# Loading x and storing the result in pairs of tiles with 4 KB a partition, in a graph network layer with residual LayerNorm

## The chip, the cores and the metric

One core of a Trainium2 chip. The metric is the device time of one execution, in microseconds, as the median of repeated runs. The kernel is written in Bass: each engine (TensorE, called PE; VectorE, DVE; ScalarE, ACT; GpSimd, POOL; SyncE, SP, which issues nearly all DMAs) has its own instruction stream, and all order between engines is made with semaphores that the program waits on and increments.

## What is computed

x has 50000 rows of 128 float32 numbers, and there are 25000 edges with 128 attributes each.

```python
sums = segment_sum(edge_attr, src, num_segments=50000)
v_e  = sums / maximum(cnt, 1)[:, None]            # mean of the attributes of a node's edges
out  = concatenate([x, v_e, u[batch]], axis=1)    # batch is all zeros
for W, b, g, bt in ((W0, b0, g0, bt0), (W1, b1, g1, bt1), (W2, b2, g2, bt2)):
    out = relu(out @ W.T + b)
    out = (out - mean(out, 0)) * rsqrt(var(out, 0) + 1e-5) * g + bt
result = layernorm(x + out, axis=-1, eps=1e-5)
```

The three batch norms need a mean and a variance over all 50000 rows, so the network runs in passes over the whole of h, which stays in SBUF. x is read twice: for the first layer, and for the residual sum at the end.

## The kernel before

A tile (a "half" in the code) is 512 rows of x: 4 rows for each of 128 partitions, 2 KB a partition, 256 KB. Two tiles make a group of 1024 rows in which partition p owns 8 rows that lie together in memory, 4 KB: tile s = 0 of the group takes the first four of each partition's rows, tile s = 1 the last four. There are NBF = 48 full groups, so NHF = 96 full tiles, and a last group of PL = 106 partitions, which gives tiles 96 and 97: NH = 98. h holds 96 tiles of 512 columns; in it the kernel keeps all s = 0 tiles first and all s = 1 tiles behind them (function half_of, line 279). Tiles 96 and 97 live in another buffer.

The stages:

- The edge stage. 25 blocks of 8 x 128 edges. For each block PE and DVE rank the edges of a node, PE projects their attributes (er buffers, 512 KB a block, 4 KB a partition), and POOL scatters the projected rows into a table in HBM by indirect DMAs, 196 of them (line 577). SP clears the table with DMAs ahead of that (clear, line 373). Beside this, PE transposes and projects XH = 58 of the x tiles: load_px (line 407) fills a ring of four xr buffers, transpose_x (line 1146) reads them, and project_x leaves the result in h. Blocks 3 to 24 take two tiles each (2(b - 3) and the next), and the tiles that are left, 43 to 57, follow in a loop behind the last block (line 1216). SP's stream for a block is feed (line 434): the clearing of a piece of table, one x tile, the edges of block b + 4, the other x tile.
- The gather stage. For each tile in the order of the list `order` (line 78), the table's rows are loaded back, divided by the counts and added to the projected x. 40 tiles get their x projected here, 58 have it in h already. The table loads wait until every scatter has landed (line 478) and until all 58 projections are done (line 486).
- Two middle layers: matmul, relu, statistics; no DMA.
- The last stage, one step for each tile q. ACT normalises the tile of h (line 796, semaphore y_ready), PE adds x to it by a matmul with the identity (line 1335) and transposes y into the same PSUM bank (line 1343); where q % 4 is 3, PE only transposes (line 1341) and DVE adds x (line 1058). DVE takes the LayerNorm statistics (line 1071), POOL and ACT turn them into a scale and a shift, and ACT (even q, line 810) or DVE (odd q, line 1085) apply them. The x tile of step q is loaded into the place of h tile q - 6 once that has been normalised, and the result is stored from there.

SP's stream of the last stage is move (line 530): at each q, load_x2 for tile q + AHEAD = q + 6, which waits for y_ready >= q + 1, and then the store of tile q - BEHIND = q - 7, which waits until that one has been applied. PE's matmul at q waits for x2_in of that tile, for the PSUM bank of q - 8, and then for y_ready. An engine's instructions run in order, and SP's issues wait in line likewise.

Of the kernel before, what the change touches and what calls it, by code (L numbers as in the profile page):

```python
# [7 lines left out]
def gnn_resnorm_kernel(nc, x, src, edge_attr, u, W0, b0, W1, b1, W2, b2, g0, bt0, g1, bt1, g2, bt2, table, out):  # L8
# [36 lines left out]
    HT = 4  # L45
    HC = HT * P
    NH = 2 * NB
    NHF = 2 * NBF
# [9 lines left out]
    ZB = (0,) + tuple(range(8, P // 2 + 1, 4))  # L58
    NZ = 2 * (len(ZB) - 1)
    EPS = 1e-5  # L60
    BEHIND = 7
    AHEAD = 6
    PART = 76
    BANKS = 8
    PER = 4
# [9 lines left out]
    MORE = 10  # L75
    XH = NBF + MORE
    NX = NH - XH
    order, xs, pj = [], 0, 0
    for j in range(NH):
        if (2 * xs * (NH - 1) + NX - 1) // (2 * (NX - 1)) == j:  # L80
            order.append((2 * xs if xs < NBF - MORE else NHF + xs - (NBF - MORE), xs, None))
            xs += 1
        else:
            k = pj * MORE // XH
            more = (pj + 1) * MORE // XH > k
            order.append((2 * (NBF - MORE + k) if more else 2 * (pj - k) + 1, None, pj))
            pj += 1
    xat = [j for j, o in enumerate(order) if o[1] is not None]
    KEPT = 6
# [12 lines left out]
    o_full = out[0:NBF * BN, :].rearrange("(g p s i) f -> p s g (i f)", p=P, s=2, i=HT)  # L102
    o_last = out[NBF * BN:N, :].rearrange("(p s i) f -> p s (i f)", s=2, i=HT)
# [7 lines left out]
    with ctx:  # L111
# [35 lines left out]
        ps = ctx.enter_context(nc.psum_tensor("ps", [P, 8, 512], fp32))  # L147
# [56 lines left out]
        h = sb("h", [P, NHF * HC])  # L204
# [17 lines left out]
        px_in = [sem(f"px_in{i}") for i in range(4)]  # L222
# [40 lines left out]
        def wait(eng, s, n):  # L263

            if not (isinstance(n, int) and n <= 0):
                eng.wait_ge(s, n)

        def np_(q):
            return PL if isinstance(q, int) and q >= NHF else P

        def hcol(q):

            if isinstance(q, int) and q >= NHF:
                return h_last[:, (q - NHF) * HT * PL:(q - NHF + 1) * HT * PL]
            return h[:, bass.ds(q * HC, HC)] if not isinstance(q, int) else h[:, q * HC:(q + 1) * HC]

        def half_of(t):
            return t if t >= NHF else t // 2 + t % 2 * NBF  # L280

        def px_half(i):

            return i + NBF if not isinstance(i, int) or i < NBF else i - MORE

        def px_bank(i):

# [8 lines left out]
        def zcol(q):  # L296


            if isinstance(q, int):
                if q < AHEAD:  # L300
                    return xr[:, q, :] if q < PER else tabr[:, q - PER, 0:HC]
                return h[:, (q - AHEAD) * HC:(q - AHEAD + 1) * HC]
            return h[:, bass.ds((q - AHEAD) * HC, HC)]

        def x2_there(eng, q, s):

            eng.wait_ge(x2_in[s], 16 * (q // BANKS + 1) if isinstance(q, int) else 2 * (q - s) + 16)

        def halves(eng, step, peel=1, per=PER):

# [21 lines left out]
        def dve_adds(s):  # L332

            return s % PER == 3
# [57 lines left out]
        def _(sp):  # L392
# [12 lines left out]
                    sp.dma_start(er[:, r, :], e_full[:, cols]).then_inc(e_in[r], 16)  # L405

            def load_px(i, s):
                wait(sp, px_T, i - 3)
                if isinstance(i, int):
                    sp.dma_start(xr[:, s, :], x_full[:, px_half(i) // NBF, px_half(i) % NBF, :]).then_inc(px_in[s], 16)  # L410
                else:
                    sp.dma_start(xr[:, s, :], x_full[:, 1, bass.ds(i, 1), :]).then_inc(px_in[s], 16)

            def pieces(a, z):
                for c in range(a + 1, z + 1):
# [37 lines left out]
            def load_x(n):  # L453
                if n < NX:
                    wait(sp, xT_done, n - 1)
                    t, s = order[xat[n]][0], n % 2
                    if t >= NHF:
                        sp.dma_start(xr[0:PL, s, :], x_last[:, t - NHF, :]).then_inc(x_in[s], 16)
                    else:
                        sp.dma_start(xr[:, s, :], x_full[:, 0, t // 2, :]).then_inc(x_in[s], 16)  # L460

            def load_table(j):
                if j < NH:
# [41 lines left out]

            def rows_of(full, last, q, k):
                if isinstance(q, int):
                    return last[:, q % 2, :] if q >= NHF else full[:, q // NBF, q % NBF, :]
                return full[:, k, bass.ds(q - k * NBF, 1), :]
# [12 lines left out]
            sp.wait_ge(mz_done, NH)  # L522
            sp.wait_ge(add_done, XH)
            for q in range(PER):
                load_x2(q, q)
            sp.wait_ge(w12T_done, 1)
            for q in range(PER, AHEAD):
                load_x2(q, q)

            def move(q, s, k=None):  # L530
                if not (isinstance(q, int) and q + AHEAD >= NH):
                    load_x2(q + AHEAD, (s + AHEAD) % BANKS, k)
                if not (isinstance(q, int) and q < BEHIND):
                    store(q - BEHIND, (s - BEHIND) % PER, k)

            for k in range(2):
                for q in range(k * NBF, k * NBF + 2 * BANKS):
                    move(q, q % BANKS)
                with sp.Fori(k * NBF // BANKS + 2, (k + 1) * NBF // BANKS - 1) as it:
                    for s in range(BANKS):  # L540
                        move(it * BANKS + s, s, k)
                for q in range((k + 1) * NBF - BANKS, (k + 1) * NBF):
                    move(q, q % BANKS)
            for q in range(NHF, NH + BEHIND):
                if q < NH:
                    move(q, q % BANKS)
                else:
                    store(q - BEHIND, (q - BEHIND) % PER)
            for s in range(PER):
                sp.wait_ge(out_w[s], 16 * len(range(s, NH, PER)))  # L550


        @block.gpsimd
        def _(pool):
# [47 lines left out]
            def add0(t, p):  # L602
                pool.wait_ge(z_out, p + 1)
                pool.sem_inc(turn, 1)
                v = hcol(half_of(t))
# [52 lines left out]
        def _(act):  # L658
# [80 lines left out]
            def relu_x(j):  # L739
                act.wait_ge(mz_done, j + 1)  # L740
                t = order[j][0]
                nc.scalar.activation(hcol(half_of(t)), ps[:, 4 + j % PER, 0:HT * np_(t)], ACT.Relu, bias=bias[:, 0:1]).then_inc(hx_ready, 1)

            def take_z(j, p):
                act.wait_ge(mz_done, j + 1)
# [2 lines left out]

            def relu_p(t, p):
                act.wait_ge(add_done, p + 1)  # L750
                v = hcol(half_of(t))
# [79 lines left out]
        def _(dve):  # L831
# [175 lines left out]

            def stat0(j):
                t, n, p = order[j]
                stat(0, half_of(t), done[0], hp_ready if n is None else hx_ready, (p if n is None else n) + 1)  # L1010
                done[0] += 1

            dve.wait_ge(px_Mc, XH)
# [93 lines left out]
        def _(pe):  # L1107
# [265 lines left out]
```

## Time and profile before

| | |
|---|---|
| median of 3 runs | 827.3 us (826.48 to 827.96) |
| the profiled execution | 829.36 us, of which the span from first to last instruction is 827.2 us |
| mean granted PE clock | 0.952 |
| busy in the span | PE 748.0, DVE 676.8, ACT 531.7, POOL 343.8 us |
| moved by DMA | 155.54 MB, mean 188 GB/s |

The stages by the profile's time: edges from 0 to about 287 us, gather to about 465, the two middle layers to about 645, and the last stage to the end. All times in the rows below are microseconds from the span's start unless marked ns. A "DMA share" is the mean busy share of the 16 DMA engines, so one engine at work for the whole of a stretch counts 0.06. Durations of PE instructions overlap somewhat where they follow each other.

### The profile page before, as it was taken

How to read it: one execution, taken by the hardware profiler on the slowest of the kernel's cores; microseconds unless marked ns; L12 is line 12 of the kernel's file. 1: busy time of each engine (PE TensorE's matmuls, PEld its weight loads, DVE VectorE, ACT ScalarE, POOL GpSimd, SP SyncE). 2: the span in 40 equal slices, each digit the busy share in tenths (PEclk: the TensorE clock that was granted, in tenths of full speed). 3: DMA queues.
4: the chain of work that ended last, by engine and by line, in shares of the span. 5: the costliest groups of instructions: out<-in, count | busy, mean ns of one | idle time of the engine just before them, and what ended most of it. 6: DMA issues, size and time to landing. Idle time of an engine off the chain costs nothing. (4 is left out here: it accounts for less than half of the span.)

```text
span 827.2 us, 17239 instructions
## 1 busy us (share of the span) xinstructions
PE 748.0 (90%) x4008; PEld 523.8 (63%) x4008; DVE 676.8 (82%) x2329; ACT 531.7 (64%) x985; POOL 343.8 (42%) x679
## 2 busy tenths in 40 slices
PE   5895999999999499999998799989999899999980
PEld 3574888888888378888886444434444566666650
DVE  7764888898985079999998788886888699999992
ACT  2232555555456347777764588866778599999992
POOL 1665677767777624444443100000000154554541
PEclk9887999999999789999998899998999999999996
DMA  8999788887536477777754300000000399999972
GB/s 282 324 307 299 227 285 255 265 251 242 153 103 187 127 235 236 221 233 223 233 175 144 109 0 0 0 0 0 0 0 0 104 308 323 320 331 322 321 272 104
DMA packets 71326, 155.54 MB, mean 188 GB/s; under 512 B 10470, under 2 KB 11454, under 8 KB 71284
## 3 DMA queue, kind: packets, MB, share of 16 engines
q1 hardware_dynamic: 65012, 142.14, 54.5%
q0 software_dynamic: 6272, 12.91, 4.8%
q8 instruction: 17, 0.28, 0.1%
q14 instruction: 25, 0.20, 0.1%
HBM read 90.32 MB, written 64.39 MB: 187 GB/s over the span
## 5 line engine op out<-in xcount | busy, mean ns | idle before, releaser
L577 POOL DMA_INDIRECT edge_table<-rows,posI x196 | 188.9, 964 | 93.8 <-issue 63.3
L994 DVE BATCH_NORM_STATS2 stats<-h (+1 forms) x288 | 195.3, 690 | 32.3 <-ACT h L785 31.6
L1320 PE MATMUL ps<-h,oneh 128*128 (+1 forms) x384 | 170.5, 606 | 7.4 <-DVE oneh L1039 7.4
L785 ACT ACTIVATE h<-ps,bias 128x512 f32 (+1 forms) x192 | 131.9, 687 | 41.8 <-PE ps L1320 35.0
L868 DVE CUSTOM_DVE_ANT_0 junk<-ohh,ps 128x392 bf16<-128x392 bf16 x196 | 109.7, 559 | 47.1 <-PE ps L1175 46.0
L1320 PEld LDWEIGHTS ps<-h,oneh 128*128 128x128 f32 x384 | 74.3, 195 | 99.9 <-issue 95.9
L606 POOL TENSOR_TENSOR h<-h,xr 128x512 f32<-128x512 f32 x58 | 73.8, 1273 | 104.2 <-ACT xr L747 90.2
L1343 PEld LDWEIGHTS ps<-ident,stage 128*128 128x128 f32 (+1 forms) x592 | 76.7, 193 | 44.2 <-ACT stage L796 25.2
L623 POOL TENSOR_TENSOR oneh<-oneh 128x8 f32<-128x8 f32 (+1 forms) x49 | 10.2, 209 | 197.4 <-DVE oneh L1071 190.8
L1343 PE MATMUL ps<-ident,stage 128*128 128x128 f32 (+1 forms) x592 | 81.2, 281 | 2.5 <-ACT stage L796 2.4
L1335 PE MATMUL ps<-h,ident 128*128 (+2 forms) x138 | 72.9, 610 | 9.1 <-ACT h L810 6.9
L796 ACT ACTIVATE stage<-h,bn_c,bn_a 128x512 f32 (+1 forms) x96 | 74.2, 802 | 6.5 <-PE ps L1343 5.7
L1175 PE MATMUL ps<-ohh,before 128*128 128x392 bf16 x196 | 67.0, 342 | 5.9 <-DVE ohl L863 5.7
L684 ACT ACTIVATE rows<-ps 128x512 f32<-128x512 f32 x48 | 28.7, 598 | 64.7 <-PE ps L1141 63.6
L810 ACT ACTIVATE h<-ps,oneh 128x128 f32 (+2 forms) x184 | 68.1, 446 | 3.2 <-POOL oneh L641 3.2
L986 DVE SCALAR_TENSOR_TENSOR oneh<-lo_row,tabr,ps 128x128 f32<-128x128 f32 (+1 forms) x172 | 47.4, 340 | 27.8 <-DMA tabr<-edge_table 22.3
L1071 DVE BATCH_NORM_STATS2 oneh<-ps 128x6 f32<-128x128 f32 (+1 forms) x296 | 63.1, 275 | 5.5 <-PE ps L1343 5.5
L862 DVE TENSOR_SCALAR ohh<-hi_row,hiF 128x392 bf16<-128x392 f16 x196 | 67.1, 342 | 0.4
L1178 PE MATMUL ps<-ohh,ohl 128*128 128x392 bf16 x196 | 66.8, 341 | 0.0
L1167 PE MATMUL ps<-ohh,notbefore 128*128 128x392 bf16 x196 | 66.6, 340 | 0.1
L1141 PEld LDWEIGHTS ps<-W0bT,stage 128*128 128x128 f32 x392 | 60.0, 201 | 6.9 <-issue 1.2
L1141 PE MATMUL ps<-W0bT,stage 128*128 128x128 f32 x392 | 62.7, 284 | 0.0
(162 smaller groups left out, 1337.4 us busy)
## 6 DMA issues: line engine op xcount, KB each, us to landing
xr<-in_x SPq DMA_DIRECT2D x100, 256.0 KB, 5.7
h<-in_x SPq DMA_DIRECT2D x90, 256.0 KB, 4.0
out<-h SPq DMA_DIRECT2D x90, 256.0 KB, 4.3
edge_table<-zero SPq DMA_DIRECT2D x28, 790.1 KB, 11.3
tabr<-edge_table SPq DMA_DIRECT2D x65, 258.0 KB, 3.2
er<-in_edge_attr SPq DMA_DIRECT2D x24, 512.0 KB, 5.3
h<-edge_table SPq DMA_DIRECT2D x33, 258.0 KB, 3.3
edge_table<-zero SPq DMA_DIRECT2D x2, 1580.2 KB, 13.1
```

The source lines that it names most:

```text
L577: pool.indirect_dma_start(out=table[:, :], out_offset=bass.IndirectOffsetOnAxis(ap=posI[0:tp(t), t:t + 1], axis=0), in_=rows[0:tp(t), b % ...
L606: nc.gpsimd.tensor_tensor(v, v, zbuf, ALU.add).then_inc(add_done, 1)
L785: nc.scalar.activation(hcol(q), ps[:, s, 0:HT * pn], ACT.Relu, bias=bias[:, l:l + 1]).then_inc(hr[l], 1)
L796: nc.scalar.activation(stage[:, s % 2, 0:HT * pn], hcol(q), ACT.Identity, bias=bn_c[:, 2:3], scale=bn_a[:, 2:3]).then_inc(y_ready, 1)
L810: last = nc.scalar.activation(zcol(q)[0:pn, c], ps[0:pn, s, c], ACT.Identity, bias=lnm[0:pn, r, 4, i:i + 1], scale=lnm[0:pn, r, 3, i:i + 1])
L862: nc.vector.tensor_scalar(ohh[0:p, r, :], hi_row[0:p, :], sc(hiF), None, ALU.is_equal)
L868: nc.vector.tensor_tensor_reduce(out=junk[0:p, i % 2, :], in0=ohh[0:p, i % 4, :], in1=ps[0:p, i % 2, 0:NT], scale=1.0, scalar=0.0, op0=ALU ...
L994: nc.vector.bn_stats(dst, hcol(q)).then_inc(stl[l], 1)
L1141: last = nc.tensor.matmul(ps[0:p, 5, i * D:(i + 1) * D], stage[:, 0, i * P:i * P + p], W0bT[:], start=True, stop=True)
L1320: nc.tensor.matmul(ps[:, s, 0:HT * pn], WS, hcol(q), start=True, stop=True).then_inc(mm[l], 1)
L1335: nc.tensor.matmul(ps[0:pn, s, :], ident[0:pn, 0:pn], zcol(q)[0:pn, :], start=True, stop=False, skip_group_check=True)
L1343: last = nc.tensor.matmul(dst, y, ident[:], start=False, stop=j == HT - 1, skip_group_check=True)
```

## The change

Tiles keep their natural order in h: tile t lies at place t, and half_of is gone. The 58 tiles projected in the edge stage are now tiles 38 to 95 (before: the s = 1 tiles of all groups and the s = 0 tiles of the last ten), and `order` names tiles accordingly; the pattern of tiles with and without x in it stays. x of the edge stage is loaded by one DMA for two tiles, into two neighbouring xr buffers, when both are free. In the last stage x is loaded and the result stored by one DMA for two tiles: 512 KB, 4 KB a partition, which are the 8 rows that a partition owns. The load of tiles q + 6 and q + 7 waits for y_ready >= q + 2, and both tiles share one semaphore. The store of a pair waits until both have been applied, and trails by 8 instead of 7. Tiles 96 and 97 are one transfer of 106 rows of 4 KB where they were two of 106 rows of 2 KB. x in the gather stage is still loaded tile by tile. No compute instruction is added, removed or resized.

```diff
-    BEHIND = 7
+    BEHIND = 8
...
-            order.append((2 * xs if xs < NBF - MORE else NHF + xs - (NBF - MORE), xs, None))
+            order.append((xs if xs < NBF - MORE else NHF + xs - (NBF - MORE), xs, None))
...
-            k = pj * MORE // XH
-            more = (pj + 1) * MORE // XH > k
-            order.append((2 * (NBF - MORE + k) if more else 2 * (pj - k) + 1, None, pj))
+            order.append((NBF - MORE + pj, None, pj))
...
+    x_pair = x[0:NBF * BN, :].rearrange("(g p i) f -> p g (i f)", p=P, i=BI)
+    x_end = x[NBF * BN:N, :].rearrange("(p i) f -> p (i f)", i=BI)
...
         def x2_there(eng, q, s):
-            eng.wait_ge(x2_in[s], 16 * (q // BANKS + 1) if isinstance(q, int) else 2 * (q - s) + 16)
+            eng.wait_ge(x2_in[s // 2], 16 * (q // BANKS + 1) if isinstance(q, int) else 2 * (q - s) + 16)
...
             def load_px(i, s):
-                wait(sp, px_T, i - 3)
-                if isinstance(i, int):
-                    sp.dma_start(xr[:, s, :], x_full[:, px_half(i) // NBF, px_half(i) % NBF, :]).then_inc(px_in[s], 16)
-                else:
-                    sp.dma_start(xr[:, s, :], x_full[:, 1, bass.ds(i, 1), :]).then_inc(px_in[s], 16)
+                if s % 2 == 0:
+                    wait(sp, px_T, i - 2)
+                    k = (i + NBF - MORE) // 2
+                    v = x_pair[:, k, :] if isinstance(i, int) else x_pair[:, bass.ds(k, 1), :]
+                    sp.dma_start(xr[:, s:s + 2, :].rearrange("p a c -> p (a c)"), v).then_inc(px_in[s // 2], 16)
...
             def load_x2(q, s, k=None):
-                wait(sp, y_ready, q - AHEAD + 1)
-                if dve_adds(s) and not (isinstance(q, int) and q < BANKS):
-                    sp.wait_ge(res_ready, (q - 11) // PER + 1)
-                sp.dma_start(zcol(q)[0:np_(q), :], rows_of(x_full, x_last, q, k)).then_inc(x2_in[s], 16)
+                wait(sp, y_ready, q - AHEAD + 2)
+                if dve_adds(s + 1) and not (isinstance(q, int) and q < BANKS):
+                    sp.wait_ge(res_ready, (q - 10) // PER + 1)
+                sp.dma_start(zcols(q, 2)[0:np_(q), :], rows_of(x_pair, x_end, q, k)).then_inc(x2_in[s // 2], 16)
             def store(q, s, k=None):
-                applied(sp, (q, s % 2))
-                sp.dma_start(rows_of(o_full, o_last, q, k), zcol(q)[0:np_(q), :]).then_inc(out_w[s], 16)
+                applied(sp, (q, 0))
+                applied(sp, (q + 1, 1))
+                sp.dma_start(rows_of(o_pair, o_end, q, k), zcols(q, 2)[0:np_(q), :]).then_inc(out_w[s // 2], 16)
...
+            for q in range(0, 2 * BANKS, 2):
+                move(q, q % BANKS)
...
             def transpose_x(i, s):
-                pe.wait_ge(px_in[s], 16 * (i // PER + 1) if isinstance(i, int) else 4 * (i - s) + 16)
+                pe.wait_ge(px_in[s // 2], 16 * (i // PER + 1) if isinstance(i, int) else 4 * (i - s) + 16)
```

## Rows read from the trace of the kernel before

**Rows 1.** A window of 20 us in the last stage, with the columns.
```profile
core 0: us, PE busy (x) PEld busy (x) DVE busy (x) ACT busy (x) POOL busy (x), PEclk, DMA share, GB/s
680.00:700.00 20.00, 18.88 (x103) 12.85 (x104) 19.62 (x85) 19.41 (x44) 9.70 (x48) 1.00 0.96 331
```

**Rows 2.** Waits from 660 to 800 us: DVE's largest (total, times, longest).
```profile
DVE h L1085 <- DVE h L1058: 1.5, 9, 0.2
```

**Rows 3.** Landing times of x loads (L516) issued from 740 to 780 us.
```profile
DMA to landing us min/median/max: 3.3/4.0/5.2
```

**Rows 4.** Timeline of SP, 780 to 800 us: issues of x loads.
```profile
782.89 0.35 SPq L516 DMA_DIRECT2D h<-in_x  x1
...
794.04 0.28 SPq L516 DMA_DIRECT2D h<-in_x  x1
...
794.99 0.33 SPq L516 DMA_DIRECT2D h<-in_x  x1
```

**Rows 5.** Timeline of PE and DVE, 786 to 827 us: tile 88.
```profile
789.73 1.13 PE L1335 MATMUL ps<-h,ident 128*128 128x512 f32 x2 [0.21 <-ACT h L810]
...
790.94 1.16 PE L1343 MATMUL ps<-ident,stage 128*128 128x128 f32 x8
...
793.72 0.84 DVE L1071 BATCH_NORM_STATS2 oneh<-ps 128x6 f32<-128x128 f32 x4
```

**Rows 6.** Timeline of 786 to 827 us: tiles 96 and 97, the end.
```profile
802.64 1.11 PE L1335 MATMUL ps<-h,ident 106*106 106x512 f32 x2 [0.20 <-ACT h L810]
...
806.50 1.08 PE L1335 MATMUL ps<-h,ident 106*106 106x512 f32 x2 [1.63 <-DMA h<-in_x]
...
808.50 1.36 DVE L1085 TENSOR_SCALAR h<-ps,oneh 128x128 f32<-128x128 f32 x4 [0.97 <-PE ps L1343]
...
814.33 1.50 ACT L810 ACTIVATE h<-ps,oneh 106x128 f32<-106x128 f32 x4 [0.65 <-POOL oneh L641]
```

**Rows 7.** A window of 2 us near the span's end, columns as in Rows 1.
```profile
822.00:824.00 2.00, 0.00 (x0) 0.00 (x0) 0.00 (x0) 0.00 (x0) 0.00 (x0) 0.50 0.13 51
```

**Rows 8.** Timeline of SP in the first 70 us: x loads.
```profile
24.72 9.45 SPq L410 DMA_DIRECT2D xr<-in_x  x4
...
56.44 2.93 SPq L410 DMA_DIRECT2D xr<-in_x  x1
```

**Rows 9.** Timelines of PE and POOL, 20 to 92 us: tile 1, PE's stall, POOL's.
```profile
50.97 0.60 PE L1150 MATMUL ps<-ident,xr 128*128 128x128 f32 x4
...
73.58 1.11 PE L1150 MATMUL ps<-ident,xr 128*128 128x128 f32 x4 [8.28 <-DMA xr<-in_x]
...
85.31 0.96 POOL L577 DMA_INDIRECT edge_table<-rows,posI  x1 [7.68 <-DVE posI L892]
```

**Rows 10.** A window of 10 us in the edge stage, columns as in Rows 1.
```profile
50.00:60.00 10.00, 9.91 (x68) 7.73 (x67) 8.25 (x39) 5.07 (x10) 6.69 (x7) 1.00 1.00 301
```

**Rows 11.** Waits of POOL from 200 to 286 us (total, times, longest): this one alone.
```profile
POOL edge_table L577 <- issue: 20.7, 68, 0.3
```

**Rows 12.** Timeline of 255 to 302 us: the end of the edge stage.
```profile
268.70 0.42 PEld L1150 LDWEIGHTS ps<-ident,xr 128*128 128x128 f32 x4 [0.42 <-DMA xr<-in_x]
...
270.06 0.60 PE L1150 MATMUL ps<-ident,xr 128*128 128x128 f32 x4
...
271.36 0.60 PE L1150 MATMUL ps<-ident,xr 128*128 128x128 f32 x4
...
274.60 0.80 SPq L460 DMA_DIRECT2D xr<-in_x  x2
...
284.26 1.01 PE L1260 MATMUL ps<-xr,pick 126*128 126x512 bf16 x2 [4.54 <-DMA rr<-rsplit]
287.36 1.77 SPq L466 DMA_DIRECT2D tabr<-edge_table  x4
...
290.19 2.16 DVE L986 SCALAR_TENSOR_TENSOR oneh<-lo_row,tabr,ps 128x128 f32<-128x128 f32 x8 [22.31 <-DMA tabr<-edge_table]
```

**Rows 13.** Landing times of edge loads (L405, 512 KB, 4 KB a partition), 90 to 250 us.
```profile
DMA to landing us min/median/max: 3.7/4.0/4.1
```

More of the change, by code:

```diff
@@ L101, in gnn_resnorm_kernel @@
     x_last = x[NBF * BN:N, :].rearrange("(p s i) f -> p s (i f)", s=2, i=HT)
-    o_full = out[0:NBF * BN, :].rearrange("(g p s i) f -> p s g (i f)", p=P, s=2, i=HT)
-    o_last = out[NBF * BN:N, :].rearrange("(p s i) f -> p s (i f)", s=2, i=HT)
+    x_pair = x[0:NBF * BN, :].rearrange("(g p i) f -> p g (i f)", p=P, i=BI)
+    x_end = x[NBF * BN:N, :].rearrange("(p i) f -> p (i f)", i=BI)
+    o_pair = out[0:NBF * BN, :].rearrange("(g p i) f -> p g (i f)", p=P, i=BI)
+    o_end = out[NBF * BN:N, :].rearrange("(p i) f -> p (i f)", i=BI)
     e_full = edge_attr[0:ETF * P, :].rearrange("(p t) f -> p (t f)", p=P)
@@ L275, in hcol @@
             return h[:, bass.ds(q * HC, HC)] if not isinstance(q, int) else h[:, q * HC:(q + 1) * HC]
-        def half_of(t):
-            return t if t >= NHF else t // 2 + t % 2 * NBF
         def px_half(i):
-            return i + NBF if not isinstance(i, int) or i < NBF else i - MORE
+            return i + NBF - MORE
         def px_bank(i):
@@ L296, in zcol, with zcols @@
         def zcol(q):
+            return zcols(q, 1)
+        def zcols(q, n):
             if isinstance(q, int):
+                if q < PER:
+                    return xr[:, q:q + n, :].rearrange("p a c -> p (a c)")
                 if q < AHEAD:
-                    return xr[:, q, :] if q < PER else tabr[:, q - PER, 0:HC]
-                return h[:, (q - AHEAD) * HC:(q - AHEAD + 1) * HC]
-            return h[:, bass.ds((q - AHEAD) * HC, HC)]
+                    return tabr[:, 0:2, :].rearrange("p a c -> p (a c)")[:, (q - PER) * HC:(q - PER + n) * HC]
+                return h[:, (q - AHEAD) * HC:(q - AHEAD + n) * HC]
+            return h[:, bass.ds((q - AHEAD) * HC, n * HC)]
         def x2_there(eng, q, s):
-            eng.wait_ge(x2_in[s], 16 * (q // BANKS + 1) if isinstance(q, int) else 2 * (q - s) + 16)
+            eng.wait_ge(x2_in[s // 2], 16 * (q // BANKS + 1) if isinstance(q, int) else 2 * (q - s) + 16)
         def halves(eng, step, peel=1, per=PER):
@@ L459, in load_x @@
                     else:
-                        sp.dma_start(xr[:, s, :], x_full[:, 0, t // 2, :]).then_inc(x_in[s], 16)
+                        sp.dma_start(xr[:, s, :], x_full[:, t % 2, t // 2, :]).then_inc(x_in[s], 16)
             def load_table(j):
@@ L507, in rows_of @@
                 if isinstance(q, int):
-                    return last[:, q % 2, :] if q >= NHF else full[:, q // NBF, q % NBF, :]
-                return full[:, k, bass.ds(q - k * NBF, 1), :]
+                    return last if q >= NHF else full[:, q // 2, :]
+                return full[:, bass.ds(k, 1), :]
             def load_x2(q, s, k=None):
-                wait(sp, y_ready, q - AHEAD + 1)
-                if dve_adds(s) and not (isinstance(q, int) and q < BANKS):
-                    sp.wait_ge(res_ready, (q - 11) // PER + 1)
-                sp.dma_start(zcol(q)[0:np_(q), :], rows_of(x_full, x_last, q, k)).then_inc(x2_in[s], 16)
+                wait(sp, y_ready, q - AHEAD + 2)
+                if dve_adds(s + 1) and not (isinstance(q, int) and q < BANKS):
+                    sp.wait_ge(res_ready, (q - 10) // PER + 1)
+                sp.dma_start(zcols(q, 2)[0:np_(q), :], rows_of(x_pair, x_end, q, k)).then_inc(x2_in[s // 2], 16)
             def store(q, s, k=None):
-                applied(sp, (q, s % 2))
-                sp.dma_start(rows_of(o_full, o_last, q, k), zcol(q)[0:np_(q), :]).then_inc(out_w[s], 16)
+                applied(sp, (q, 0))
+                applied(sp, (q + 1, 1))
+                sp.dma_start(rows_of(o_pair, o_end, q, k), zcols(q, 2)[0:np_(q), :]).then_inc(out_w[s // 2], 16)
             sp.wait_ge(mz_done, NH)
             sp.wait_ge(add_done, XH)
-            for q in range(PER):
+            for q in range(0, PER, 2):
                 load_x2(q, q)
             sp.wait_ge(w12T_done, 1)
-            for q in range(PER, AHEAD):
+            for q in range(PER, AHEAD, 2):
                 load_x2(q, q)
@@ L531, in move @@
                 if not (isinstance(q, int) and q + AHEAD >= NH):
-                    load_x2(q + AHEAD, (s + AHEAD) % BANKS, k)
+                    load_x2(q + AHEAD, (s + AHEAD) % BANKS, k if k is None else k + AHEAD // 2)
                 if not (isinstance(q, int) and q < BEHIND):
[L534 to L544, printed above, removed]
+                    store(q - BEHIND, (s - BEHIND) % BANKS, k if k is None else k - BEHIND // 2)
+            for q in range(0, 2 * BANKS, 2):
+                move(q, q % BANKS)
+            with sp.Fori(2, NHF // BANKS - 1) as it:
+                for s in range(0, BANKS, 2):
+                    move(it * BANKS + s, s, it * PER + s // 2)
+            for q in range(NHF - BANKS, NH + BEHIND, 2):
                 if q < NH:
@@ L547, in _ @@
                 else:
-                    store(q - BEHIND, (q - BEHIND) % PER)
+                    store(q - BEHIND, (q - BEHIND) % BANKS)
             for s in range(PER):
-                sp.wait_ge(out_w[s], 16 * len(range(s, NH, PER)))
+                sp.wait_ge(out_w[s], 16 * len(range(s, NH // 2, PER)))
         @block.gpsimd
@@ L604, in add0 @@
                 pool.sem_inc(turn, 1)
-                v = hcol(half_of(t))
+                v = hcol(t)
                 nc.gpsimd.tensor_tensor(v, v, zbuf, ALU.add).then_inc(add_done, 1)
@@ L741, in relu_x @@
                 t = order[j][0]
-                nc.scalar.activation(hcol(half_of(t)), ps[:, 4 + j % PER, 0:HT * np_(t)], ACT.Relu, bias=bias[:, 0:1]).then_inc(hx_ready, 1)
+                nc.scalar.activation(hcol(t), ps[:, 4 + j % PER, 0:HT * np_(t)], ACT.Relu, bias=bias[:, 0:1]).then_inc(hx_ready, 1)
             def take_z(j, p):
@@ L750, in relu_p @@
                 act.wait_ge(add_done, p + 1)
-                v = hcol(half_of(t))
+                v = hcol(t)
                 nc.scalar.activation(v, v, ACT.Relu, bias=bias[:, 0:1]).then_inc(hp_ready, 1)
@@ L1009, in stat0 @@
                 t, n, p = order[j]
-                stat(0, half_of(t), done[0], hp_ready if n is None else hx_ready, (p if n is None else n) + 1)
+                stat(0, t, done[0], hp_ready if n is None else hx_ready, (p if n is None else n) + 1)
                 done[0] += 1
```

## The prediction, made before the changed kernel was run

> **What bounds the kernel now.** I read the slices of busy time first, to see which stages move data at all; then windows and waits of the two stages that the change touches; then the timelines where a stage begins and ends, because a stage bound by an engine can still end on a transfer.
>
> The last stage looks like a DMA stage: the DMA engines are busy for 0.96 of the time at 331 GB/s. But DVE is busy for 19.62 of 20 us, ACT for 19.41 [rows 1]. The waits settle it: in 140 us the largest entry of DVE is 1.5 us in all, for its own results, and none is for a transfer [rows 2]. From 660 us to about 803 DVE is the bound and the DMA just keeps up; x lands in a median of 4.0 us, at most 5.2 [rows 3].
>
> The end of that stage is another matter. Tile 97's x is issued at 794.99, and PE waits for it until 806.50 [rows 4, 6]: 11.4 us where the others take 4. Behind the last apply (814.33 to 815.83 [rows 6]) nothing is busy, and the DMA share is 0.13 at 51 GB/s [rows 7]. 0.13 is two of 16 engines. So the transfers of 106 partitions run on two engines at 51 / 2 = 25.5 GB/s each, and the two last tiles, 2 x 217 KB, take 434 / 51 = 8.5 us either way. The Trainium skill's DMA: Bandwidth & Descriptors, "Why a DMA increments its semaphore by 16 and not by 1", has the rule: a DMA takes the largest number of engines up to 16 that divides both sides' slowest dimension. That is 2 for 106 rows; the trace agrees, and by it 106 rows of 4 KB stay on two.
>
> The edge stage ends when the scatters have landed: DVE waits 22.3 us for the table, whose load is issued at 287.36 [rows 12]. Late in the stage POOL issues its scatters back to back, 0.3 us of issue between them and no other wait [rows 11]. So what POOL loses early is never won back. It loses 7.68 us at 77 to 85 us because PE stood still for 8.28 us, until 73.58, for x tile 4 (the fifth use of the ring), issued at 56.44 [rows 8, 9]. Around the issue the DMA share is 1.00 [rows 10]: SP has filled the queue with clearing, edges and x, and tile 4 comes when all before it has moved.
>
> **Part one, the early edge stage.** Tile 4 now shares its DMA and its semaphore with tile 5. Both are 512 KB, so PE goes on when 256 KB more have moved: 262 KB at 301 GB/s [rows 10] is 0.9 us, at 331 [rows 1] 0.8. SP is not held longer by the new wait (tiles 0 and 1 transposed: PE did that at 50.97 [rows 9], SP comes to this load at 56.44). POOL and all that follows shift by as much. Tiles 0 to 3 are issued as two DMAs for four; SP gets past them sooner (9.45 us of issuing [rows 8]), but the queue is full, the order of the bytes is the same, and nothing arrives sooner. I take +0.8 us; bounds 0 (the larger rows win it back) and +1.5.
>
> **Part two, the steady blocks of the edge stage.** A pair is issued when the second transpose of block b is done, and is used in block b + 2, at least a block later, and a block is 8 scatters at 86 / 68 = 1.26 us, 10 us [rows 11]; it lands in about 4.0 us, since an edge load has its very shape and takes 3.7 to 4.1 [rows 13]. Queued behind that wait on SP are the edges of block b + 4 and the next clearing. Before, the second x tile of feed already waited for the same transpose, with the clearing behind it, and the edges have blocks of slack. Nothing.
>
> **Part three, the tail of the edge stage.** Here 15 tiles follow each other, one per 1.31 us (270.06, 271.36 [rows 12]). Before, load i left after transpose i - 4, three steps ahead (3.9 us), and PE waited once, 0.42 us [rows 12]. Now a pair leaves after transpose i - 3, so the lead is two steps. Two pairs are in the ring, so a pair takes max(2.62, (L + 1.9) / 2), with L the landing time and 1.9 one step and the 0.6 us of the transposes. L = 4.0 [rows 13] gives 2.95, 0.3 us more for each of 6 pairs: 2 us. L = 5.2, what the late single tile took here, gives 3.55: 5.6 us. This is hidden by POOL's scatters up to a point. The chain behind the transposes is the x loads at 274.60, the nine small loads of counts, PE at 284.26 to 285.27; DVE starts at 290.19 on the table [rows 12]. Slack 290.2 - 285.3 = 4.9 us. So 0 is what I take, and 5.6 - 4.9 = +0.7 the bound, +1.5 if pairs are slower than any load here.
>
> **Part four, the gather stage and the layers.** The same transfers, tile sizes, order of work; only addresses differ. Nothing.
>
> **Part five, the steady last stage.** The bytes are the same, and DVE is the bound, so faster transfers can win only the 2 us of waits [rows 2], none of which is on a transfer. The lead shrinks. Counting back from tile 97, the load at 782.89 is tile 89's. The pair of 88 and 89 has the same condition, so it leaves then; PE uses 88 at 789.73 [rows 4, 5]: 6.8 us. A pair lands later than a tile: 4.0 [rows 3], plus 0.8 for its own second half, plus 0.8 for a store that is twice as long ahead of it, 5.6 us, and 6.8 from the worst. Should one be late, tile 88's sum is there at 792.1 and DVE takes it at 793.72 [rows 5], another 1.6 us. Up to 8.4 us costs nothing. I take 0, bound +1.5. Half as many issues on SP are worth nothing, since SP waits most of the time.
>
> The Trainium skill's Perfetto Trace Analysis, "DMA Optimizations", speaks for the change: transfers grown from 2 KB to 4 KB can improve throughput dramatically when a kernel is DMA-bound. By its letter the stage at share 0.96 should gain; by rows 2 it cannot, beyond the places where a transfer is waited for.
>
> **Part six, the end.** x of tiles 96 and 97 is one DMA, under the condition that 97 had, so it leaves at 794.99, and tile 96's half starts 0.95 us later than at 794.04 [rows 4]. Both halves run on the same two engines, so the pair lands between 806.4 (the engines did something else meanwhile) and 807.4; I take 806.9. Before, PE did tile 96 at 802.64 and needed from 806.50 to 808.50 for tile 97 alone [rows 6]. Now it starts both at 806.9 and needs twice 2.0: the last sum is ready at 810.9 for 808.5, +2.4 us. DVE's order (apply 93, statistics of 97), POOL's and ACT's short chain and the last apply follow it as in rows 6. The last store leaves after both applies, as before, and carries the same 434 KB on two engines: 0. Bounds: +1.9 and +2.9 for the landing; if larger rows sped the two engines by a tenth, 0.85 us less on the load and as much on the store, so +0.2 at least.
>
> **Sum.** 0.8 + 0 + 0 + 0 + 0 + 2.4 = +3.2 us. The profiled execution, 829.4, becomes 832.6. It stands 2.1 us above the median of the runs, so 827.3 becomes 830.5.
>
> **Rivals.** (a) Rows of 4 KB move faster. It speaks for it that tile 4, the end load and the end store are each waited for; against it, nothing here shows a rate for each row size, and edge loads of 4 KB rows land no faster than their bytes would ask. The point from which it decides is a tenth of the rate: in the 17 us that tile 4 spends in the queue, at most a third of the bytes are x, and that wins 17 / 3 / 10 = 0.5; the end wins 1.7; so 3.2 - 2.2 = +1.0, 828.3: no change that can be measured. (b) The same with a fifth or more, which is the skill's rule at its strongest; worked out here it wins 1.0, 3.4 and the short waits, so -1.2 to -2.5: 825.5. (c) The pair comes too late in the last stage. From 8.4 us of landing on, DVE waits; if one pair in four of 46 misses by 0.5 us, 6 us: 836.5. For it, two queues' worth of bytes travel in bursts; against it, 5.2 at worst now. (d) The edge tail outruns its slack (L of 6): +1.5 more, 832. (e) The change does not reach the chip as written, its rows being cut into 2 KB pieces again: then rate gains fall away, the joint waits stay, and the result is the forecast.
>
> **Chances.** Forecast with (e) 0.52, (a) 0.20, (b) 0.13, (c) 0.06, (d) 0.09. A measurement of this kernel tells about 0.2% (1.7 us) from no change. The forecast lies at +3.2, most of its own range (828.8 to 832.0) beyond that; a tenth of all chances is the part of it that stays within. So faster 0.13, same 0.20 + 0.05 = 0.25, slower 0.62. The range that should hold 8 in 10 takes in (a) and (d), reaches down to the milder end of (b) and leaves out (c): 826.0 to 833.0.
>
> **What the new profile would show.** PE's wait for x at about 65 us grows from 8.3 to 9.1 and POOL's from 7.7 to 8.5; the first table load moves from 287.4 to 288.2; the transposes' tail ends near 277 and shows short waits for x. DVE stays above 0.98 busy from 660 to 800 us with no wait for a DMA, and x pairs land in 5 to 6 us. PE waits some 4 us for the last pair, and the last 10 us again show a share of 0.13. A last stage shorter by more than 2 us between its first and its 95th tile would refute part five; a share at the end that is not 0.13 would refute part six; PE waiting for x in steady state would make it (c).

## The result and the profile after

The changed kernel is slower: a median of 832.5 us in 20 runs against 827.0 us for the kernel before in 20 runs beside it, a ratio of 1.0055 (95% interval 1.0032 to 1.0077), +4.5 us. The ratio is taken over the fast executions alone, without the few in a slower state of the chip, and is no quotient of the medians, which lie 5.5 us apart. A second group of runs gave 1.0071 (1.0043 to 1.0099), +5.9 us, with 5.3 us between the medians. Single executions of either kernel spread over more than 10 us, so one profile cannot be compared with another by its span: the profiled execution of the changed kernel happens to have a span of 825.8 us, less than the 827.2 us of before. It has to be read stage by stage.

The page of the changed kernel, busy time with instruction counts, then packets and landing times of its DMAs:

```profile
PE 745.2 (90%) x4008; PEld 520.5 (63%) x4008; DVE 677.0 (82%) x2329; ACT 531.8 (64%) x985; POOL 344.1 (42%) x679
...
DMA packets 53109, 155.52 MB, mean 188 GB/s; under 512 B 8466, under 2 KB 9450, under 8 KB 53068
...
h<-in_x SPq DMA_DIRECT2D x45, 512.0 KB, 5.5
out<-h SPq DMA_DIRECT2D x45, 512.0 KB, 6.0
```

The same bytes travel in fewer packets (71326 before), so the larger rows did reach the chip, and the engines have the work they had. Between 660 and 780 us nothing changed, which answers [rows 1, 2]. A window of the changed kernel, columns as in [rows 1]:

```profile
700.00:740.00 40.00, 37.52 (x209) 25.69 (x208) 39.38 (x169) 38.81 (x88) 19.84 (x98) 1.00 0.96 324
```

And DVE's largest entry in its waits from 660 to 800 us (total, times, longest), again for its own results and 1.5 us in all:

```profile
DVE h L1086 <- DVE h L1059: 1.5, 9, 0.2
```

The loss is at the end. These are lines of the timeline of the changed kernel, 780 to 827 us, and answer [rows 4, 6]:

```profile
789.60 0.29 SPq L519 DMA_DIRECT2D h<-in_x  x1
...
796.70 0.60 PE L1342 MATMUL ps<-ident,stage 128*128 128x128 f32 x4
800.62 2.01 PE L1336 MATMUL ps<-h,ident 106*106 106x512 f32 x2 [3.32 <-ACT h L811]
802.42 1.91 PE L1344 MATMUL ps<-ident,stage 128*106 128x128 f32 x8
804.13 1.92 PE L1336 MATMUL ps<-h,ident 106*106 106x512 f32 x2
805.84 1.57 PE L1344 MATMUL ps<-ident,stage 128*106 128x128 f32 x8
...
813.29 1.50 ACT L811 ACTIVATE h<-ps,oneh 106x128 f32<-106x128 f32 x4 [0.65 <-POOL oneh L642]
```

The last pair of x tiles is issued at 789.60; PE begins tile 96 at 800.62, 11.0 us later, after 3.3 us of idling. The profile names ACT's apply as the releaser. That apply is tile 90's, and the bank that tile 96 needs was tile 88's, free one apply (3.1 us) sooner, so the wait is for x; in the next profile of the same kernel, e1 below, the line says DMA. From 800.62 to 807.41 (805.84 + 1.57) PE needs 6.8 us for two tiles. Windows of 2 us of the changed kernel show why, in the third column from the right, the granted clock:

```profile
798.00:800.00 2.00, 0.00 (x0) 0.00 (x0) 1.89 (x8) 2.00 (x5) 1.14 (x6) 1.00 0.68 270
800.00:802.00 2.00, 1.38 (x2) 0.73 (x3) 1.56 (x8) 0.89 (x3) 0.54 (x2) 0.53 0.27 111
802.00:804.00 2.00, 2.00 (x9) 1.58 (x8) 0.00 (x0) 0.00 (x0) 0.00 (x0) 0.50 0.56 225
...
822.00:824.00 2.00, 0.00 (x0) 0.00 (x0) 0.00 (x0) 0.00 (x0) 0.00 (x0) 0.50 0.12 51
```

After the 3.3 us without a matmul, the clock is 0.50, the lower of its two levels, 1.2 GHz, and DVE and ACT run dry behind PE. The last row answers [rows 7]: the store of tiles 96 and 97 again goes at 51 GB/s on two engines' worth of share.

From marks like these, read from the timelines, comes a table for all kernels of this study (us), one profile each. "Table" is the issue of the first table load, which ends the edge stage. "Layers done" is DVE's aggregate of the third batch norm. "Last x" is the issue of the last x load (of tile 97's, or of its first piece, where it is loaded by itself), and the last column the time from there to the end of the span.

| kernel | table | table to layers done | layers done to last x | last x to end |
|---|---|---|---|---|
| before | 287.4 | 358.1 | 149.6 | 32.2 |
| changed | 282.8 | 357.4 | 149.4 | 36.2 |
| e1, changed again | 286.7 | 357.3 | 149.2 | 36.7 |
| e2, edge pairs alone | 289.5 | 355.9 | 151.1 | 32.1 |
| e3, last pairs alone | 285.5 | 356.6 | 149.5 | 36.1 |
| e4, PE kept busy, too late | 287.0 | 357.0 | 149.7 | 39.3 |
| e5, tiles 96 and 97 apart | 285.2 | 356.7 | 149.4 | 31.5 |
| e6, PE kept busy | 287.4 | 356.7 | 149.4 | 33.2 |
| e7, before, rows cut | 284.6 | 356.0 | 149.7 | 23.5 |
| e8, changed, rows cut | 287.1 | 357.3 | 149.4 | 23.7 |
| e9, e8 with loads one step later | 287.8 | 356.4 | 153.3 | 21.2 |
| e10, e8 with loads two steps later | 286.2 | 356.7 | 156.2 | 20.8 |
| e11, e7 again | 285.3 | 355.8 | 149.0 | 22.8 |
| e12, e8 again | 281.8 | 357.2 | 149.4 | 23.8 |

The first column varies by 7.7 us between executions, whichever way x is loaded there; the last one differs by 0.1 to 0.7 us between two profiles of one kernel and has clear steps between kernels. Where the last x load itself moves (e9, e10), only the sum of the last two columns can be compared: 173.2 us for e7, e8 and e12, 174.5 for e9, 177.0 for e10.

What spread there is in the third column comes from the first steps of the last stage. All kernels begin it with the same 2.4 us wait of PE. Here are the first tile's transposes, behind that wait, in the kernel before and in e11:

```profile
648.29 2.06 PE L1343 MATMUL ps<-ident,stage 128*128 128x128 f32 x8 [2.37 <-ACT stage L796]
...
643.97 1.16 PE L1347 MATMUL ps<-ident,stage 128*128 128x128 f32 x8 [2.37 <-ACT stage L800]
```

They take 1.16 us in e11 and 1.94 to 2.08 us in the thirteen other profiles. DVE's first addition of x comes 8.4 us behind "layers done" in e11, 11.4 in e2, 11.1 and 11.2 in e9 and e10, and 9.8 to 10.1 in the rest. So e2's 151.1 and e11's 149.0 say nothing of how x is loaded.

### The profile page after: what moved, and what is told of

It is laid out like the page before. It is cut to its first block and busy times, and to the rows that moved or that the text cites. A ratio compares the mean times of both kernels' runs of the same rounds, so it can differ in the third digit from the quotient of the medians.

```text
span 825.8 us, 17100 instructions
## 1 busy us (share of the span) xinstructions
PE 745.2 (90%) x4008; PEld 520.5 (63%) x4008; DVE 677.0 (82%) x2329; ACT 531.8 (64%) x985; POOL 344.1 (42%) x679
## 5 line engine op out<-in xcount | busy, mean ns | idle before, releaser
L995 DVE BATCH_NORM_STATS2 stats<-h (+1 forms) x288 | 195.3, 690 | 32.1 <-ACT h L786 31.4
L1344 PEld LDWEIGHTS ps<-ident,stage 128*128 128x128 f32 (+1 forms) x592 | 78.4, 196 | 45.0 <-ACT stage L797 24.4
L1336 PE MATMUL ps<-h,ident 128*128 (+2 forms) x138 | 74.7, 624 | 10.6 <-ACT h L811 10.0
L1142 PEld LDWEIGHTS ps<-W0bT,stage 128*128 128x128 f32 x392 | 57.5, 194 | 6.4 <-issue 0.5
L694 ACT ACTIVATE h<-ps 128x512 f32 (+1 forms) x58 | 34.6, 597 | 40.5 <-PE ps L1162 40.5
```

The lines of the kernel that those rows point to most:

```text
L1336: nc.tensor.matmul(ps[0:pn, s, :], ident[0:pn, 0:pn], zcol(q)[0:pn, :], start=True, stop=False, skip_group_check=True)
L1344: last = nc.tensor.matmul(dst, y, ident[:], start=False, stop=j == HT - 1, skip_group_check=True)
```

## The experiments

Theory A: what the change costs sits behind the last x load, where a transfer on two engines is now waited for by both tiles and PE's clock falls. Rival B: the edge stage loses too. Rival C: pairs come too late in the last stage.

**e1, the changed kernel again.** No edit.

> The changed kernel once more, unaltered, for a second profile and as the reference of this group. Theory A (the end): what the change costs sits behind the last x load. From the issue of that load to the end of the span the kernel before takes 32.2 us and the changed one 36.2, of which 2.9 are PE's slower clock after a longer wait; the time is 3 to 6 us above the kernel before. Rival B (the edge stage): the table load comes later than the 287.4 us of the kernel before in this profile, by 2 us or more. The first profile, where it came at 282.8, would then be a lucky one.

Measured: 832.0 us for 826.7, ratio 1.0071 (1.0043 to 1.0099). The table load at 286.7 is not later than before's, so B has no support here, and the end is 36.7 us. This time the profile names the transfer (PE's timeline, 800 to 815 us):

```profile
805.41 2.01 PE L1336 MATMUL ps<-h,ident 106*106 106x512 f32 x2 [4.51 <-DMA h<-in_x]
```

**e2, pairs in the edge stage alone.** Natural order in h; the last stage goes tile by tile.

```diff
...
-                return full[:, k, bass.ds(q - k * NBF, 1), :]
+                g, odd = k
+                return full[:, odd, bass.ds(g, 1), :]
...
+                if s % 2 == 0:
+                    wait(sp, px_T, i - 2)
+                    k = (i + NBF - MORE) // 2
+                    v = x_pair[:, k, :] if isinstance(i, int) else x_pair[:, bass.ds(k, 1), :]
+                    sp.dma_start(xr[:, s:s + 2, :].rearrange("p a c -> p (a c)"), v).then_inc(px_in[s // 2], 16)
...
```

> Natural order in h and pairs of x tiles in the edge stage; the last stage loads and stores tile by tile as before. Theory A: within 1.5 us of the kernel before (my sum had +0.8), and 32 us from the last x load to the end. Rival B: 2 us or more slower than before, with the table load at 289 us or later.

Measured: 828.1 us, ratio 1.0016 (0.9988 to 1.0044): no difference that can be measured. Its end is 32.1 us. In its one profile the table load came at 289.5, as B wanted, but the kernel is not 2 us slower, and by itself the mark says little: in e12, with the same edge stage, it came at 281.8.

**e3, pairs in the last stage alone.** In the edge stage, single loads again:

```diff
-                if s % 2 == 0:
-                    wait(sp, px_T, i - 2)
...
+                wait(sp, px_T, i - 3)
+                k = (i - s % 2 + NBF - MORE) // 2
+                v = x_full[:, s % 2, k, :] if isinstance(i, int) else x_full[:, s % 2, bass.ds(k, 1), :]
+                sp.dma_start(xr[:, s, :], v).then_inc(px_in[s], 16)
...
```

> Natural order in h and pairs in the last stage; the edge stage loads x tile by tile as before. Theory A: 3 to 5 us slower than the kernel before, with 36 us from the last x load to the end. Rival B: at most 3 us slower. Rival C (pairs come too late in the last stage): PE waits for x between 660 and 790 us and the stage is longer than 149.5 us up to the last x load.

Measured: 829.1 us, ratio 1.0022 (0.9990 to 1.0053), that is +1.8 us, between -0.8 and +4.4. The end is 36.1 us, as expected, the stage up to the last x load 149.5, and PE waits for no x in it. The time came out lower than A's 3 to 5 us, though its interval reaches there. The runs don't say how the 5.9 us of e1 divide between e2's +1.4 and e3's +1.8 with their intervals; the marks do, for the end.

**e4, PE kept busy before the last pair.** The changed kernel, with WARM = 14 matmuls whose results nobody reads:

```diff
+            WARM = 14
...
+                if isinstance(q, int) and q == NHF:
+                    applied(pe, (q + 2 - BANKS, s % 2))
+                    for _ in range(WARM):
+                        nc.tensor.matmul(ps[:, 2, 0:P], ident[:], lo1_row[:], start=True, stop=True)
```

> The changed kernel, with 14 matmuls of 128 columns on PE, into a PSUM bank that is free, ahead of its wait for the last pair of x tiles. They add no result; they only keep PE at work for some 3 us. Theory A says that the fall of the granted clock to 0.50 during that wait costs 2.9 us: with PE busy the clock stays at 1.00, tiles 96 and 97 take 4 us on PE instead of 6.8, and the end from the last x load on is 33 to 34 us instead of 36.2. Rival: the clock is not what costs, PE waits for something else, and the end stays at 36 us.

Measured: 835.4 us, ratio 1.0107 (1.0074 to 1.0141), worse than the changed kernel, end 39.3 us. The expectation failed by its own construction (PE's timeline of e4, 800 to 815 us; the 14 matmuls appear as x28):

```profile
804.74 6.27 PE L1338 MATMUL ps<-lo_row,ident 128*128 128x128 f32 x28 [3.45 <-ACT h L811]
810.85 1.03 PE L1341 MATMUL ps<-h,ident 106*106 106x512 f32 x2
```

The extra matmuls waited 3.45 us for a bank that tile 96 does not need. Behind that they ran for 6.27 us, where the same matmuls take 3.39 in e6 below, and only then was the clock back: tile 96's x matmuls took 1.03 us here for 2.01 in the changed kernel. This wait was for a bank and not for a transfer, and the clock was low behind it too.

**e5, tiles 96 and 97 loaded apart.** PE waits for tile 97 by a semaphore of its own (x_in[2]); both are still stored by one DMA.

```diff
...
+                if isinstance(q, int) and q == NHF:
+                    for i in range(2):
+                        sp.wait_ge(y_ready, q - AHEAD + 1 + i)
+                        sp.dma_start(zcol(q + i)[0:PL, :], x_last[:, i, :]).then_inc((x2_in[0], x_in[2])[i], 16)
+                    return
```

> The changed kernel with tiles 96 and 97 loaded by two DMAs of 2 KB rows on semaphores of their own, tile 96 at y_ready >= 91 and tile 97 at y_ready >= 92, as before the change; all other pairs stay, and the last store is one DMA for both. Theory A: the joined last load is what costs 4 us, so the end from the last x load on goes back from 36.1 to 36.7 us to 32 to 33, PE does tile 96 without a wait, and the kernel is 4 us faster than the changed one, within 2 us of the kernel before. Rival B: the end stays above 35 us, or the kernel stays 4 us above the kernel before although its end is short.

Measured: 826.2 us, ratio 1.0004 (0.9977 to 1.0030): all pairs but this one are in it, and no loss can be measured. The end is 31.5 us from tile 97's load at 791.3, and 32.2 from tile 96's at 790.6 (PE's timeline of e5, 795 to 806 us):

```profile
799.22 1.11 PE L1344 MATMUL ps<-h,ident 106*106 106x512 f32 x2 [0.21 <-ACT h L819]
800.33 1.12 PE L1352 MATMUL ps<-ident,stage 128*106 128x128 f32 x8
802.46 1.08 PE L1344 MATMUL ps<-h,ident 106*106 106x512 f32 x2 [1.01 <-DMA h<-in_x]
```

Tile 96 fills a part of the time in which tile 97's transfer is still on its way. PE's wait is 1.0 us, and the matmuls behind it take 1.08 us, as at the full clock. The last store is a joint one as in the changed kernel, so it is the joint load that costs the time.

**e6, PE kept busy, in the bank of tile 96.**

```diff
+            WARM = 14
...
+                if isinstance(q, int) and q == NHF:
+                    for _ in range(WARM):
+                        nc.tensor.matmul(ps[:, s, 0:P], ident[:], lo1_row[:], start=True, stop=True)
```

> The changed kernel with the 14 extra matmuls again, now into the bank that tile 96 uses next, so that they wait for nothing that tile 96 does not wait for. In e4 they waited for one more apply (3.45 us of idling, so the clock had fallen before they began) and ran at half clock for 6.3 us. Theory A (clock): they start at once behind tile 95, the clock stays at 1.00, tiles 96 and 97 take 4.0 us from the start of the first x matmul instead of 6.8, and the end is 33 to 34.5 us against 36.1 to 36.7. Rival: the clock falls all the same, and the end is 36 us or more.

Measured: 828.9 us, ratio 1.0024 (0.9994 to 1.0053), some 3 us less than e1 by the medians (e1 ran in another group), end 33.2 us. PE's timeline of e6 from 790 to 812 us:

```profile
801.32 3.39 PE L1337 MATMUL ps<-lo_row,ident 128*128 128x128 f32 x28 [0.21 <-ACT h L811]
804.54 1.02 PE L1340 MATMUL ps<-h,ident 106*106 106x512 f32 x2
...
807.14 1.04 PE L1348 MATMUL ps<-ident,stage 128*106 128x128 f32 x8
```

A window of 2 us of e6:

```profile
804.00:806.00 2.00, 2.00 (x15) 1.48 (x14) 1.36 (x7) 0.70 (x3) 0.46 (x2) 1.00 0.36 145
```

The same wait is there, filled with work, the clock stays at 1.00 (2.4 GHz), and the two tiles take 3.6 us from 804.54 to 808.18 (807.14 + 1.04) instead of 6.8. That is the clock's part of the end: about 3 us. The joint wait's own part is what is left, 33.2 us for the 32.2 of before: 1 us.

**e7 and e8, the last rows cut in two transfers**, for loads and stores, in the kernel before (e7) and in the changed one (e8, shown):

```diff
+                cut = ((0, 96), (96, PL)) if isinstance(q, int) and q >= NHF else ((0, P),)
+                for a, z in cut:
+                    sp.dma_start(zcols(q, 2)[a:z, :], rows_of(x_pair, x_end, q, k)[a:z]).then_inc(x2_in[s // 2], 16)
...
```

> The kernel before, with the loads and stores of tiles 96 and 97 cut into rows 0 to 95 and 96 to 105: 16 and, by the rule of the largest divisor, 10 engines instead of two. The 8.5 us in which 434 KB go through two engines become about 1.5. Theory: PE no longer waits for tile 97 (1.6 us), and the last store lands 3 to 4 us after the last apply instead of 10.4. The end from the last x load on falls from 32.2 to 23 to 25 us, and the kernel is 7 to 9 us faster. Rival: the end is bound by the landing of any store to HBM or by engines shared with earlier stores, and less than 3 us are won.

Measured: 819.5 us, ratio 0.9932 (0.9907 to 0.9956), -5.6 us, less than expected from an end of 23.5 us, 8.7 less than before's. Its repetition e11 gave -9 us, which is as expected.

> The changed kernel with the same cut for the last pair's load and store. Theory A: with the two-engine transfer gone, the pair lands in 5 to 6 us, in time, the joint wait costs nothing, and what is left between this kernel and e7 is the edge stage alone: 0 to +1.5 us. It would be 11 to 13 us faster than the changed kernel. Rival B: it stays 3 us or more behind e7, so the pairs cost something away from the end.

Measured: 818.5 us, ratio 0.9919 (0.9887 to 0.9951), 1 us below e7 and, by the ratios of e1 and e8, some 12.5 us below the changed kernel; end 23.7 us. PE's timeline of e8 near tile 96:

```profile
801.78 1.11 PE L1340 MATMUL ps<-h,ident 106*106 106x512 f32 x2 [0.21 <-ACT h L815]
```

Windows of 2 us of e8 behind the last apply:

```profile
814.00:816.00 2.00, 0.00 (x0) 0.00 (x0) 0.00 (x0) 0.01 (x1) 0.00 (x0) 0.50 0.57 154
816.00:818.00 2.00, 0.00 (x0) 0.00 (x0) 0.00 (x0) 0.00 (x0) 0.00 (x0) 0.50 0.18 64
```

PE has no wait for the pair, and the last store is over 3.6 us after the last apply (814.0). The DMA share of 0.57 is nine of 16 engines' worth where it was two: both transfers were slow because 106 rows went through two engines.

**e9 and e10, loads of the last stage one and two steps later**, on e8:

```diff
-                wait(sp, y_ready, q - AHEAD + 2)
+                wait(sp, y_ready, q - AHEAD + 3)
```

and + 4 for e10.

> e8 with every load of a pair in the last stage one step (1.6 us) later: it waits for y_ready >= q - 3 instead of q - 4. Part five of the prediction says that a pair has a lead of 6.8 us and that DVE takes up to 1.6 us more before it waits. Now the lead is 5.2 us, a pair lands in 5.2 to 5.5: PE begins to wait for x, a few tenths, but DVE does not, and the time is that of e8 within 1.5 us. Rival (c) of the prediction in its mild form: there is no such slack, and the stage grows by 0.3 us a pair, 10 us or more.

Measured: 818.1 us, ratio 0.9886 (0.9833 to 0.9940), from four runs: one step later costs nothing that can be told. Its profile has 1.3 us more than e8 from "layers done" to the end; 1.1 of them arise before DVE's first addition of x, where e2 lost as much with nothing loaded later. Between 660 and 780 us PE and DVE wait for no transfer, and behind that PE waits for x three times, 2.1 us in all. But part of the reason is not the slack that the expectation counted on: issued later, the pairs of e9 also landed sooner, in a median of 4.0 us for e8's 5.2. The landing times of e9's x loads from 660 to 780 us:

```profile
DMA to landing us min/median/max: 3.6/4.0/5.6
```

Why they land sooner was not looked into.

> The same, two steps later (y_ready >= q - 2): the lead is 3.6 us and with DVE's 1.6 us it is 5.2, just under what a pair takes to land. Part five: now DVE waits 0.1 to 0.5 us a pair, PE waits 1.6 to 2 us a pair, and the stage grows by 5 to 20 us. If it does not grow, the slack is larger than I worked out; if it grows by 60 us or more (1.5 us a pair), smaller.

Measured: 822.1 us, ratio 0.9959 (0.9925 to 0.9994), 3.6 and 4.6 us above e8 and e12, and by the marks 3.8 us more from "layers done" to the end, of which 1.2 arise before DVE's first addition. That is less than the 5 to 20 us that were expected. Waits of e10 from 660 to 780 us:

```profile
PE ps L1340 <- DMA h<-in_x: 6.3, 9, 1.0
...
DVE h L1090 <- PE ps L1348: 0.5, 2, 0.3
```

PE waits 6.3 us for some 37 pairs, 0.2 us a pair where 1.6 to 2 were expected, and DVE loses 0.5 us to PE. Here too the pairs land sooner, in a median of 4.4 us. So the pairs of the last stage have at least one step of slack beyond what they need, and rival C is out.

**e11 and e12, e7 and e8 once more.**

> e7 once more, with e12 beside it, to narrow down what the pairs do away from the end. Part one of the prediction wants e12 0.8 us above this one. Rival: the two agree within 0.2% or e12 is ahead, since what PE waits for early in the edge stage changes by several us from run to run and one more x tile in the queue does not show.

> e8 once more, with e11 beside it. Part one: 0.8 us above e11 (0 to 1.5), so some 818.5 to 820.5 us. Rival: no difference that can be measured, or below e11, as e8 was 1 us below e7.

Measured: 817.1 us, ratio 0.9890 (0.9849 to 0.9931), and 817.5 us, ratio 0.9898 (0.9863 to 0.9933). Over both groups the changed kernel with the cut is 1.1 us below and 0.5 us above the kernel before with the cut. From "layers done" to the end e7, e8 and e12 take 173.2 us each, so in the last stage the pairs neither cost nor win anything. (e11 has 171.8, by the early full clock of its first steps.) For the whole kernel no cost and no gain of the pairs can be told.

## Why the prediction came out as it did

The time lies in the range (832.5 in 826.0 to 833.0) and is slower, as forecast; the change was +4.5 and +5.9 us where I had +3.2. The sum was too low by its last term, and its first term is not shown, as follows.

**What bounds it.** Right for the last stage. Up to the last x load it is DVE's, 149.2 to 149.7 us in before, in the changed kernel and in all versions that load at the same steps but e2 and e11, which differ in their first steps (151.1, 149.0). A DMA share of 0.96 did not make it a DMA stage. The Trainium skill's Perfetto Trace Analysis, "DMA Optimizations", says that transfers grown from 2 KB to 4 KB can improve throughput dramatically when a kernel is DMA-bound. No run here shows such a gain: but for the end of this stage nothing in it waited for a transfer, and at the end, where something did, two engines moved 51 GB/s with rows of 2 KB [rows 7] and with rows of 4 KB. For the edge stage, that POOL never wins back what it loses early is borne out roughly: in the twelve profiles with one long pause of POOL that ends between 81 and 88 us, the first table load comes 200.3 to 203.2 us after that pause.

**Part one, the early edge stage, +0.8.** Not shown. PE's wait for x tile 4 was 8.3 us in before and 5.8 and 5.2 in the two profiles of the changed kernel, though e3 with single loads had 5.3 and e7 3.8. The new profile was to show waits of 9.1 us for PE and 8.5 for POOL and the table load at 288.2; they were 5.8, 4.1 and 282.8. Over all fourteen profiles the table load comes at 285.7 us on average in the four with single loads in the edge stage and at 286.1 in the ten with pairs, and single profiles vary by 7.7 us. So the term is smaller than what this stage varies by itself, and e11 and e12 differ by 0.5 us. I should have given it a wider bound on both sides: the profile of before showed one execution with a long wait, and I took it for typical.

**Parts two to four, 0.** Nothing speaks against them. In the tail of the edge stage PE's matmuls wait for x three times, 0.76, 0.76 and 0.53 us by the changed kernel's timeline; they end at 272.8 us (277 forecast), 10 us before the table load is issued: the scatters hide it, as worked out.

**Part five, 0.** Right, with its landing times: between 660 and 780 us pairs land in a median of 5.5 us (5.6 forecast), 5.8 at most. Whether the slack is the 8.4 us of the working is not shown: e9 and e10 took one and two steps from it at a cost of nothing measurable and of some 4 us, but the pairs landed sooner there, in 4.0 and 4.4 us.

**Part six, the end, +2.4.** The mechanism is right and the size was not: it is 36.2 and 36.7 us for 32.2, so +4.0 and +4.5, and with the tiles loaded apart (e5) it is 31.5. The landing was worked out well, 11.0 and 12.2 us after the issue for the 11.9 forecast (tile 97's 11.4 us before is 11.5 by its own rows). The step that failed is "needs twice 2.0" for the two tiles on PE. I took the duration from a PE that had waited 1.6 us and still had its full clock; behind the 3.3 us and 4.5 us that I forecast myself ("PE waits some 4 us") the clock was at 0.50 and the two tiles took 6.8 and 6.1 us (in e1 the clock came back during tile 97, whose last matmuls took 1.04 us). With the 6.8 us for 4.0 the term is 2.4 + 2.8 = +5.2 us, and 0.9 of it was paid back by the earlier landing in the first profile, which leaves +4.3 for the +4.0 that the marks show. e6 shows the same wait without the fall: 3.6 us for the two tiles, and an end 1 us longer than before's. So at the full clock even +2.4 was too much.

**The last store, 0.** Right: 51 GB/s and 11.0 us from the last apply (814.8) to the end, for 11.4 before. Larger rows did not speed up the two engines, so (a) and (b) fall for the end, which was the larger part of what they were to win, and the time of 832.5 is far from their 828.3 and 825.5.

**What stays open.** The end accounts for 4.0 to 4.5 us. The runs say 4.5 and 5.9, with intervals of some 2 us to each side, and 5.5 and 5.3 by the medians. Whether another microsecond is lost in the edge stage can't be told: e2 has +1.4 with an interval of -1.0 to +3.6, e12 and e8 against e11 and e7 +0.5 and -1.1.

## What to carry to other kernels

Two transfers joined into one make every consumer wait for the last byte, so look at the slowest of them, not at the typical one: here the last pair of the 98 tiles, with 106 partitions for 128, made the change a loss, and mending that pair was worth more than anything that the pairs moved (832 to 818 us, and the kernel before 827 to 818 us). When a term of the sum says that PE will idle for a few microseconds, price the work behind it at the lower clock as well.

## What the runs showed of the hardware

A transfer of 106 partitions ran on two engines' worth of share, 0.12 to 0.13 at 51 GB/s, whether its rows were 2 or 4 KB; with its loads and stores cut into 96 and 10 rows the end of the kernel before was 8.7 us shorter, and that of the changed kernel 12.5 us. TensorE's granted clock stayed at 1.00 through an idle wait of 1.6 us (1.08 us for the matmuls behind it [rows 6]) and was at 0.50 behind waits of 3.3 to 4.5 us (2.01 us). Behind the 2.4 us wait at the start of the last stage it was low in thirteen profiles and at full in one (1.94 to 2.08 us and 1.16 us for the same work). In e4 it was back at 1.00 after 6.3 us of matmuls, and in e6 it did not fall, because the wait was filled with matmuls whose results nobody reads. Landing times changed with the time of issue: pairs of 512 KB landed in a median of 5.2 us in e8 and in 4.0 us in e9, where they left one step later. And one execution's wait is not a kernel's: PE's wait for the fifth x tile of the edge stage was anything from 3.8 to 8.6 us in fourteen profiles.
